# Storing a step's relative offsets to DRAM in four parts instead of two

**Profile.** How to read it: one execution, slowest core, us unless ns; L and a number is a source line. 1 busy time by engine, 2 the same in 40 slices (tenths; PEclk the granted TensorE clock), 3 DMA queues, 4 the chain that set the end, 5 groups by cost and what they waited for, 6 DMA issues and landing times. The chain is left out here.

```text
span 429.6 us, 13080 instructions; the slowest of 8 cores (411.9 to 429.6 us)
## 1 busy us (share of the span) xinstructions
PE 380.0 (88%) x5157; PEld 284.7 (66%) x5157; DVE 295.0 (69%) x784; ACT 263.0 (61%) x573; POOL 102.1 (24%) x166
## 2 busy tenths in 40 slices
PE   6887777798899899999887999999994989999996
PEld 6764554476677676666665777777663855777896
DVE  5752477575687787687775778887522879989871
ACT  4455777785577678787774778774201249744630
POOL 4433111322211322322313223222000720022000
PEclk9898985579699989999896999999999999999999
DMA  7977888999979899999999898996693100000002
GB/s 205 307 230 194 240 255 264 318 241 327 304 223 297 288 294 304 284 272 295 267 328 273 293 298 266 316 300 203 187 305 126 26 0 2 3 2 0 2 24 75
DMA packets 44701, 90.67 MB, mean 211 GB/s; under 512 B 7968, under 2 KB 20384, under 8 KB 44384
## 3 DMA queue, kind: packets, MB, share of 16 engines
q1 hardware_dynamic: 34624, 57.58, 40.6%
q0 software_dynamic: 10016, 32.25, 27.8%
HBM read 49.96 MB, written 39.58 MB: 208 GB/s over the span
## 5 line engine op out<-in xcount | busy, mean ns | idle before, releaser
L713 DVE CUSTOM_DVE_ANT_0 bias<-ap_s,bias 128x512 f32<-128x512 f32 x128 | 87.8, 686 | 47.0 <-issue 40.8
L667 POOL DMA_DIRECT2D bias<-offset_scratch x128 | 68.7, 538 | 198.5 <-DMA offset_scratch<-offs 167.5
L813 ACT ACTIVATE bias<-bias,a_low 128x512 f32<-128x512 f32 x128 | 92.4, 722 | 28.2 <-DVE a_low L713 27.3
L731 DVE COPY probs_turned<-ap_t 128x512 f32<-128x512 f32 x128 | 87.9, 687 | 1.8 <-PE ap_t L887 1.8
L950 PEld LDWEIGHTS ap_rel<-probs_turned,rel_w 128*64 128x64 f32 x1792 | 65.5, 144 | 33.1 <-issue 24.6
L867 PE MATMUL ap_r<-table,q_st 64*128 64x320 f32 (+2 forms) x192 | 73.0, 431 | 14.8 <-ACT offs L794 12.6
L950 PE MATMUL ap_rel<-probs_turned,rel_w 128*64 128x64 f32 x1792 | 82.3, 236 | 2.5 <-DVE a_picked L752 1.1
L878 PE MATMUL ap_s<-k_st,q_st 64*128 64x512 f32 x128 | 70.2, 548 | 7.1 <-DVE a_low L713 7.1
L887 PEld LDWEIGHTS ap_t<-identity,bias 64*128 64x128 f32 x1024 | 60.2, 151 | 19.0 <-issue 17.3
L887 PE MATMUL ap_t<-identity,bias 64*128 64x64 f32 x1024 | 64.5, 241 | 4.3 <-DVE probs_turned L731 2.5
L796 ACT ACTIVATE offs<-ap_r 128x640 f32<-128x640 f32 x64 | 44.8, 699 | 24.1 <-PE ap_r L867 21.4
(11 more groups left out here) (184 smaller groups left out, 560.7 us busy)
## 6 DMA issues: line engine op xcount, KB each, us to landing
offset_scratch<-offs SPq DMA_DIRECT2D x192, 144.0 KB, 5.7
bias<-offset_scratch POOLq DMA_DIRECT2D x96, 256.0 KB, 6.3
offset_scratch<-offs SPq DMA_DIRECT2D x64, 112.0 KB, 4.4
bias<-offset_scratch POOLq DMA_DIRECT2D x32, 192.0 KB, 4.7
rel_w<-in_table_v SPq DMA_DIRECT2D x8, 640.0 KB, 16.1
q_st<-q_scratch SPq DMA_DIRECT2D x16, 128.0 KB, 7.0
k_st<-k_scratch SPq DMA_DIRECT2D x16, 128.0 KB, 6.6
w_raw<-in_w SPq DMA_DIRECT2D x2, 1024.0 KB, 11.1
```

Of the source, the lines that this page charges most:

```text
L667: pool.dma_start(bias[:, (STEPS * b + load) % BIAS_SLOTS, 0:moved(load // H)], bass.AP(offset_dram.tensor, offset_dram.offset + load % RD_ ...
L713: nc.vector.tensor_tensor_reduce(out=bias[:, place], in0=ps_s[:], in1=bias[:, place], scale=1.0, scalar=NEG, op0=ALU.add, op1=ALU.min, acc ...
L731: nc.vector.tensor_copy(probs_t[:, lb % 2, :, h].rearrange("p c (a l) -> p c a l", a=2), turned_halves.rearrange("p a c l -> p c a l")).th ...
L813: nc.scalar.activation(bias[:, place], bias[:, place], ACT.Exp, bias=low[:, place:place + 1], scale=-1.0, accum_out=sums[:, lb, h:h + 1]). ...
```

**Starting point.**

| | us |
|---|---|
| time, median of 3 runs | 438.93 (436.14 to 443.76) |
| the profiled execution: its own time | 431.69 |
| span of its slowest core (core 6) | 429.6 |
| PE busy | 380.0 (88%) |
| DVE busy | 295.0 (69%) |
| ACT busy | 263.0 (61%) |
| queue of SyncE's DMAs (hardware_dynamic), share of 16 engines | 40.6% |
| queue of GpSimd's DMAs (software_dynamic), share of 16 engines | 27.8% |

**Reference program.**

```python
x: (16, 512, 256); 16 heads of 16
rel_pos = jnp.arange(L)[None, :] - jnp.arange(L)[:, None] + (MAX_LEN - 1)
rel_k = relative_k[rel_pos]
rel_v = relative_v[rel_pos]
scores = jnp.einsum('bhld,bhrd->bhlr', Q, K) * scale
scores = scores + jnp.einsum('bhld,lrd->bhlr', Q, rel_k)
attn = jax.nn.softmax(scores, axis=-1)
out = jnp.einsum('bhlr,bhrd->bhld', attn, V)
out = out + jnp.einsum('bhlr,lrd->bhld', attn, rel_v)
```

**Patch.** A step's offsets are stored in four parts of 32 rows and not in two of 64. Part i holds rows that need only a window of columns: `moved + size` of them, which with `moved` = 512 is 544 columns for 32 rows and 576 for 64, and with `moved` = 384 (one block of four) 416 and 448. The semaphore value that the waits look for follows from the count.

```diff
 R_SLOTS, RD_SLOTS, BIAS_SLOTS = 6, 16, 10
 IN_FLIGHT = 8
-PARTS_STORED = 2
+PARTS_STORED = 4
 WRITTEN = 16 * PARTS_STORED
```

**Predicted.** The prediction took the attention stage as the bound, with SyncE's queue becoming its limit: 560 issues x 0.64 = 358 us, 100 us over the stretch (50 us at 0.55 us). It took +80 us on 439: 519 us, between 465 and 550 us.

**Outcome.** The edit cost 11.9% of the run time.

The changed kernel took 487.05 us (median of 4 runs, 485.64 to 499.18) beside 439.02 us for the kernel before on the same chip: 1.1186 times, with a 95% interval of 1.1118 to 1.1253. Some executions run with one die at a lower clock; the ratios leave them out, and this one is therefore not the quotient of the two medians (1.109). The profiled execution has a span of 486.0 us on its slowest core, core 4; the kernel before had 429.6 us.

What follows compares the result with a forecast made beforehand.

Steps and rivals of the forecast that it cites:

- the forecast's own sum: SyncE's queue in the attention stage: 560 issues x 0.64 = 358 us, 100 us more than the 258 us stretch has.
- SyncE's queue, not the DMA engines, would become the limit: Attention stage: 256 added issues make SyncE the limit, +80 us taken; DMA engines are about 0.9 busy there.
- An issue of 32 rows would cost about what one of 64 rows costs: SyncE's stores: issue time taken as independent of what it moves, starts 0.64 to 0.66 us apart.
- The stretch would be as long as issues of typical length add up to: Attention stage: SyncE's 560 issues times 0.64 us give 358 us, or 308 us at 0.55 us, against 258 us.
- The opposite case: SyncE's stores: 32 rows issue in half, 0.32 us; SyncE needs 211 us, total 433 us; chance within 2% 0.09.
- Smaller bytes, a few us at most: Stores of 544 columns for 576: 5.6% fewer bytes on the DMA engines, worth a few us at most.
- GpSimd's loads would get their last part later: GpSimd's loads, already waiting 167.5 us for these stores, get their last part later each step; no separate size.

**Why the prediction was right, and what it mis-sized.**

The main cause of the slowdown: SyncE's queue has four issues a step where it had two, each store of 32 rows holds it for about 0.46 us from start to start whether it carries 544 or 576 columns, and with the loads and some long issues a step takes it 2.46 us on average, where the kernel before did a whole step in 2.02 us. The number that shows it is the same four stores with two of them issued by GpSimd: 1.025 times the kernel before, when SyncE issuing all four is at 1.119. The two traces agree: the stretch from the first store to the last grew by 56.3 us, the whole span by 56.4 us, and SyncE's pauses of more than 0.15 us in that stretch shrank from 54.0 to 1.9 us.

- *The forecast was 519 us, between 465 and 550 us, most likely slower.* The time was 487.05 us, inside the range and on the forecast side. By the medians the loss was 48 us, where 80 us were forecast. That the range held it is in part luck: two errors, below, went opposite ways. With the true spacing of 0.46 us the forecast's own sum comes to 266 us, only 8 us more than the stretch of 258 us had, and so to some 447 us, which lies under the range.
- *SyncE's queue, not the DMA engines, would become the limit.* Right. SyncE's transfers took 35.4% of the 16 engines' time after and 40.6% before. Adding two stores of 8 KB a step to the kernel before, with its large stores untouched, took 1.21 times its time, and eight stores a step took 716.19 us, where the kernel before took 432.8.
- *An issue of 32 rows would cost about what one of 64 rows costs, 0.64 us from start to start.* This is the step that failed. An issue directly behind another of its kind took 0.42 to 0.43 us for 32 rows and 0.60 us for 64, so they start 0.46 to 0.47 and 0.64 us apart. The forecast read "does not follow the bytes" off loads of 128 and 512 KB, and took that for "is always the same". Those 604 ns of a load of queries belonged in part to what stood ahead of it, a store of 64 rows: behind stores of 32 rows the same load takes 550 ns. Nor were 445 to 597 ns the least for 64 rows, as it was put, but the least and the median; and the timeline rows that were read as issues 0.64 to 0.66 us apart have 1.35 us for two (0.64 us is right for issues back to back in the whole trace). In fact there is a floor, and the stores of 64 rows were above it. With 0.46 us for the stores and 0.64 us for the 48 other issues, SyncE has 512 x 0.46 + 48 x 0.64 = 266 us of work, not 358 us.
- *The stretch would be as long as issues of typical length add up to.* This missed too, the other way, and so hid part of the miss. 266 us is 48 us short of the 314.6 us that the stretch took. Waits are 1.9 us of these at most. Counted one by one in the trace, 39 of the 512 issues took over 0.7 us, up to 2.1 us, and held SyncE for some 33 us beyond 0.45 us each; the kernel before had 30 such issues among 256. A queue that hardly waits pays for every one of them; one that pauses for 54 us of 258 has room to absorb some, which is argued here and not measured. The other 13 us or so are pauses of 0.1 us, and not 0.04, ahead of a step's first store, and stores that take 0.52 to 0.54 us because a load stands ahead of them.
- *The opposite case, in which an issue follows its rows and the kernel ends at 433 us.* It was half true: 32 rows did take less than 64. But going on to 16 rows brought no more (421 ns), so there is a floor of 0.42 us, and four issues at the floor, 1.84 us from start to start, leave nearly nothing of a 2.02 us step. Its sum was off as well: 512 x 0.32 + 48 x 0.64 is 195 us and not 211, which changes nothing in it.
- *Smaller bytes, a few us at most.* Right: four stores of 32 rows with the 576 columns of before took 483.64 us, which is 1.117 times the kernel before and no different from the change within the noise.
- *GpSimd's loads would get their last part later.* Right: they waited 216.0 us for the stores, up from 167.5 us, although a store landed 2.1 us sooner. Most of these 2.1 us are not the smaller store's doing but the emptier DMA engines': in the kernel with the two small stores added, stores of 64 rows landed in 3.3 us too, and with the engines as full as before stores of 32 rows took 4.0 us (the four stores split between SyncE and GpSimd) and stores of 64 rows 5.0 us (the two stores split). A landing time counts from the issue. The fourth issue starts about 1.4 us after the first, and the steps queue up behind one another. Then the delay comes round: ScalarE's copies waited 61.8 us for a slot of `offs`, and TensorE's products of the next offsets 46.8 us for ScalarE.

The Trainium skill, DMA: Bandwidth & Descriptors, section "Issuing engines are not separate DMA queues", says that starting DMAs from several engines at once saves only the sequencer's time to start them, which is usually small beside the DMA. The first half is what the split stores show. The second holds here for a single store (0.43 us of issue, 3.3 us to landing), but not for the kernel: landings overlap, issues of one queue do not, and four of them, with a load in some steps, fill a step.

Not settled: with the two stores of before split between SyncE and GpSimd the kernel took 1.008 times the time before, with the four stores split it took 1.025. How these 1.7% divide between finer DMAs and GpSimd's third issue in a step was not measured. By the medians they put what anything but SyncE's issuing cost in the change at some 7 us of 48; by the ends of the intervals (1.0033 to 1.0128 and 1.015 to 1.0347) it can be anything from 1 to 14 us.

**What to carry to other kernels.**

Count the issues of each queue in one step of a pipeline, multiply by the spacing of issues that stand back to back in the trace, and compare with the step's time: a queue that still waits for its data has slack, and one that has stopped waiting is the limit, however idle the DMA engines are. Cutting a transfer finer lengthens the queue's work and shortens its landing by less than a trace of the slower kernel suggests, since idler DMA engines shorten it too, and the time of an issue has to be read from the shape that will be used, as there is a floor that smaller pieces do not go below. When a queue is full, moving issues to an engine with free time can get most of the loss back (four fifths here), and fewer, larger transfers avoid it altogether, as the two stores of before do.

**What the hardware showed beyond that.**

The time of an issue depends on what stands before it. A store of 32 rows took 302 ns at the least, after a wait, and about 426 ns right behind another; one of 64 rows 445 and 597 ns. The small store of 16 rows took 0.58 us right behind one of 64 rows and 0.42 us right behind one of its own kind; and a store of 64 rows right behind the small one took 0.45 us, no more than after a wait. So most of the extra time goes with the issue ahead and not with the one that takes it. It looks as if an issue ends only when the one before it has been worked off, which no run here tests directly.

The long issues seem to have a common source. In the changed kernel 35 of the 39 that took over 0.7 us overlap a packet of the two instruction queues, of which there are 63 in the span, and 28 of the other 473 do; with eight stores a step it is 28 of 29, and before the change 21 of 30. So they look like the fetching of instructions that SyncE needs, or of others' that slow it. That is argued from the overlap and not shown: a long issue overlaps more of anything.

TensorE's granted clock was lower where TensorE was idler: 0.932 of full speed on the slowest core before, 0.891 after, and 0.658 with eight stores a step, where TensorE was at the lower of its two levels, 1.2 GHz, for much of the stage (0.58 of full speed from 30 to 574 us). It can hardly have made that kernel slower in the stage, where SyncE waited 3.6 us at most for ScalarE's copies, but its busy time for the same 5,157 products rose from 380.0 to 391.5 and 486.3 us, so a busy share read alone would hide how idle it was. The granted clock over the span in 40 slices with eight stores a step, in tenths of full speed:

```profile
PEclk9976655555665665555555556556556759799999
```

It falls when the attention stage begins, stays low as long as SyncE's queue is at its limit, and rises with the dense work at the end.
